# Attention in a vision tower: weighted values of both head halves in one PSUM bank, TensorE alternating between the halves

**Trace summary.** One profiled execution on the slowest core, in us unless ns is written; L12 is line 12 of the kernel. 1 busy time (PEld: TensorE's weight loads), 2 busy tenths in 40 slices (PEclk: granted clock), 3 DMA queues, 4 the chain that ended last, 5 costly groups with the idle time before them and its releaser, 6 DMA issues.

```text
span 614.4 us, 10596 instructions
## 1 busy us (share of the span) xinstructions
PE 522.6 (85%) x2872; PEld 335.9 (55%) x2873; DVE 325.5 (53%) x930; ACT 223.9 (36%) x504; POOL 309.0 (50%) x525
## 2 busy tenths in 40 slices
PE   6599979989873189999999992767799899989996
PEld 4384434489753146666656652333344798735654
DVE  0136869957796712222222221688679676664443
ACT  0003456634652022232222320232467345754441
POOL 0016977757493213233233321366666565558885
PEclk9699979969995579999999997699789799979999
DMA  4369800000011311111111211241000000000000
GB/s 160 107 215 420 344 1 2 0 1 1 3 46 36 73 32 43 44 51 37 49 47 39 51 34 41 70 135 33 0 2 1 1 1 1 2 1 21 18 22 20
DMA packets 15571, 33.81 MB, mean 55 GB/s; under 512 B 4184, under 2 KB 9287, under 8 KB 14390
## 3 DMA queue, kind: packets, MB, share of 16 engines
q1 hardware_dynamic: 13046, 26.62, 12.3%
q0 software_dynamic: 2496, 6.85, 3.9%
HBM read 27.58 MB, written 5.88 MB: 54 GB/s over the span
## 4 chain that ended last, share of the span: by engine, by line
PE 63%; DVE 12%; issue 8%; POOL 7%; DMA 4%; SPq 3%; ACT 2%; DVEq 1%; POOLq 0%; ACTq 0%
PE psum L1504 20%; PE psum L1528 10%; PE psum L608 6%; PE psum L750 6%; PE psum L313 4%; PE psum L731 3%; PE psum L478 3%; PE psum L1513 3%; SPq L256 2%; DMA scr<-expert_outputs 2%; PE psum L833 2%; DVE work L572 2%; DVE work L553 2%; POOL rstd L408 2%; PE psum L1498 1%
## 5 line engine op out<-in xcount | busy, mean ns | idle before, releaser
L1504 PE MATMUL psum<-w_gu,work 128*128 (+1 forms) x296 | 144.5, 613 | 2.1 <-ACT work L1337 2.1
L1504 PEld LDWEIGHTS psum<-w_gu,work 128*128 128x128 f32 (+1 forms) x296 | 53.5, 192 | 45.9 <-issue 42.3
L1301 POOL DMA_INDIRECT expert_outputs<-work,dst_u x26 | 25.7, 987 | 95.1 <-DVE work L1405 55.7
L1528 PE MATMUL psum<-w_dn,work 128*128 (+1 forms) x296 | 70.1, 380 | 0.8 <-ACT work L1361 0.8
L1434 DVE SCALAR_TENSOR_TENSOR work<-psum,work 128x512 f32<-128x512 f32 x26 | 19.5, 751 | 87.6 <-PE psum L1504 87.6
L553 POOL TENSOR_TENSOR work<-work,headmask_sb 128x296 f32<-128x296 f32 x66 | 51.9, 814 | 23.3 <-ACT work L523 23.3
L478 PE MATMUL psum<-wqkv_sb,work 128*111 128x512 f32 (+1 forms) x176 | 62.8, 503 | 0.3 <-ACT work L437 0.3
L1361 ACT ACTIVATE work<-psum 128x512 f32<-128x512 f32 (+1 forms) x37 | 21.5, 581 | 106.7 <-PE psum L1513 106.7
L1528 PEld LDWEIGHTS psum<-w_dn,work 128*128 128x128 f32 (+1 forms) x296 | 52.3, 186 | 8.1 <-issue 1.5
L608 PE MATMUL psum<-work 128*37 128x296 f32 x264 | 54.2, 454 | 2.4 <-DVE work L553 2.3
L716 POOL TENSOR_TENSOR work<-v_all,imgmask_sb 111x256 f32<-111x256 f32 x66 | 38.5, 612 | 21.6 <-PE psum L750 21.6
(11 more groups left out here) (168 smaller groups left out, 941.6 us busy)
## 6 DMA issues: line engine op xcount, KB each, us to landing
w_gu<-gate_up SPq DMA_DIRECT2D x9, 1024.0 KB, 16.1
w_dn<-down SPq DMA_DIRECT2D x9, 512.0 KB, 17.2
w_gu<-patches SPq DMA_DIRECT2D x11, 333.0 KB, 3.0
scr<-expert_outputs SPq DMA_DIRECT2D x10, 222.0 KB
wqkv_sb<-wqkv SPq DMA_DIRECT2D x2, 768.0 KB, 5.9
expert_inputs<-scr SPq DMA_DIRECT2D x11, 111.0 KB
out<-work SPq DMA_DIRECT2D x10, 111.0 KB
w_gu<-tok_w SPq DMA_DIRECT2D x2, 384.0 KB, 4.1
```

The costliest lines, as they stand in the source:

```text
L1301: pool.indirect_dma_start(ys_d[:, :], bass.IndirectOffsetOnAxis(dst_u[:, i:i + 1], 0), yv[s], None).then_inc(ys[s], 16)
L1504: mm = T.matmul(b_[0:R, :], xT[s][:, c * R:(c + 1) * R], gu[:, ds(e * (4 * FF) + c * 2 * FF + o, FF)], start=c == 0, stop=c == 1)
L1528: mm = T.matmul(yb[0:R, 0:D], hT[:, c * R:(c + 1) * R], dn[:, ds(e * (4 * D) + c * D, D)], start=c == 0, stop=c == 3)
```

**Timings so far.**

| | us |
|---|---|
| measured, median of 3 (lowest, highest) | 613.29 (608.26, 615.4) |
| profiled execution, span | 614.4 |
| TensorE busy / VectorE / GpSimd / ScalarE | 522.6 / 325.5 / 309.0 / 223.9 |
| scores matmuls, L608, 264 records, sum of durations as listed | 54.2 |
| value matmuls, L750, 704 records | 40.9 |
| transposes of the exponentials, L731, 176 records | 25.1 |
| GpSimd products for the value blocks, L716, 66 | 38.5 |

**Reference program.**

```python
def _L0_attn_ref(x, Wq, Wk, Wv, Wo):
    ...
    scores = jnp.einsum('bhqd,bhkd->bhqk', q, k) / jnp.sqrt(jnp.asarray(dk, jnp.float32))
    causal_mask = jnp.arange(s)[None, :] > jnp.arange(s)[:, None]
    scores = jnp.where(causal_mask, -jnp.inf, scores)
    weights = jax.nn.softmax(scores, axis=-1)
    out = jnp.einsum('bhqk,bhkd->bhqd', weights, v)
    out = out.transpose(0, 2, 1, 3).reshape(b, s, h * dk)
    return jnp.einsum('bsi,oi->bso', out, Wo)
```

**Patch.** In C both halves now write one bank, `f` = 1 at partitions 64 to 100, and the matmuls go head by head through both halves. One reciprocal and one scaling over 101 partitions take the place of two over 37 each. VectorE sets the 32 partitions 32 to 63 of both output banks to 1 at the start of C, where it cleared two 111x768 staging tiles. D copies 101x384 in place of 37x768 and does three transposes per tile in place of six. In B the loops over half and image change places, and TensorE waits for both halves' blocks ahead of the first matmul.

```diff
@@ -601,9 +601,10 @@
                         T.matmul(sbank(s, b)[:, 0:HH * Q], selq_sb[:, :], causal_sb[:, :],
                                  start=True, stop=False, skip_group_check=True)
                     pe.wait_ge(bla, base + t + 1)
-                    for f, blocks in ((0, bl0), (1, bl1)):
-                        pe.wait_ge(blocks, base + t + 1)
-                        for b in range(G):
+                    pe.wait_ge(bl0, base + t + 1)
+                    pe.wait_ge(bl1, base + t + 1)
+                    for b in range(G):
+                        for f in range(2):
                             k0 = (f * G + b) * HH * Q
                             mm = T.matmul(sbank(s, b)[f * HALF:f * HALF + Q, 0:HH * Q],
                                           qkT[s][:, f * W + b * Q:f * W + (b + 1) * Q],
@@ -618,16 +619,16 @@
             take = area()
             prT = [take(W, HH * 128) for _ in range(2)]
             vblk = [take(W, H * VW) for _ in range(2)]
-            rc = [take(Q, HH * G) for _ in range(2)]
-            ex, pt, pte0, pte1, vb_, pv0, pv1, rc0, rc1, oe0, oe1, vone = (
-                shared(x) for x in ("c_exp", "c_transposed", "c_prT0", "c_prT1", "c_vblock", "c_out0",
-                                "c_out1", "c_recip0", "c_recip1", "c_scaled0", "c_scaled1", "c_ones"))
-            pte, pvd, rcd, oed = (pte0, pte1), (pv0, pv1), (rc0, rc1), (oe0, oe1)
+            rc = [take(SR, HH * G) for _ in range(2)]
+            ex, pt, pte0, pte1, vb_, pv, rcd, oed, vone = (
+                shared(x) for x in ("c_exp", "c_transposed", "c_prT0", "c_prT1", "c_vblock", "c_out",
+                                "c_recip", "c_scaled", "c_ones"))
+            pte = (pte0, pte1)
             clr = shared("d_clear")
             take = area(C_COLS)
-            on = [take(W, G * D) for _ in range(2)]
+            on = [take(SR, G * 128) for _ in range(2)]
             tpb = lambda s, f: bank[2 * s + f]
-            ob = lambda s, f: bank[4 + 2 * s + f]
+            ob = lambda s: bank[4 + s]
 
             def b_over(eng):
 
@@ -636,27 +637,27 @@
             def copy_prT(eng, fn, t, s, f):
                 eng.wait_ge(pt, base + t + 1)
                 if later(t, 2):
-                    eng.wait_ge(pv1, base + t - 1)
+                    eng.wait_ge(pv, base + t - 1)
                 n3 = lambda a: a.rearrange("p (h q) -> p h q", q=128)[:, :, 0:SR]
                 fn(n3(prT[s][:, f * 512:(f + 1) * 512]), n3(tpb(s, f)[0:W, :])).then_inc(pte[f], 1)
 
-            def blocks(t, s, f):
-
-                return ob(s, f)[0:Q, 0:HH * VW].rearrange("p (h b d) -> p h b d", h=HH, b=G)
-
-            def recip(dve, t, s, f):
-                dve.wait_ge(pvd[f], base + t + 1)
-                if later(t, 1):
-                    dve.wait_ge(oed[f], base + t)
-                V.reciprocal(rc[f].rearrange("p (h b) -> p h b", h=HH),
-                             blocks(t, s, f)[:, :, :, DK]).then_inc(rcd[f], 1)
-
-            def scale(dve, t, s, f):
-                dve.wait_ge(rcd[f], base + t + 1)
-                o4 = scr[0:Q, ds(t * SCR, G * D)].rearrange("p (b h d) -> p h b d", b=G, d=DK)
-                V.tensor_tensor(o4[:, f * HH:(f + 1) * HH, :, :], blocks(t, s, f)[:, :, :, 0:DK],
-                                rc[f].rearrange("p (h b) -> p h b", h=HH).unsqueeze(3).broadcast_to([Q, HH, G, DK]),
-                                ALU.mult).then_inc(oed[f], 1)
+            def blocks(s):
+
+                return ob(s)[0:SR, 0:HH * VW].rearrange("p (h b d) -> p h b d", h=HH, b=G)
+
+            def recip(dve, t, s):
+                dve.wait_ge(pv, base + t + 1)
+                if later(t, 2):
+                    dve.wait_ge(oed, base + t - 1)
+                V.reciprocal(rc[s].rearrange("p (h b) -> p h b", h=HH),
+                             blocks(s)[:, :, :, DK]).then_inc(rcd, 1)
+
+            def scale(dve, t, s):
+                dve.wait_ge(rcd, base + t + 1)
+                o4 = scr[0:SR, ds(t * SCR, G * 128)].rearrange("p (b h d) -> p h b d", b=G, d=DK)
+                V.tensor_tensor(o4, blocks(s)[:, :, :, 0:DK],
+                                rc[s].rearrange("p (h b) -> p h b", h=HH).unsqueeze(3).broadcast_to([SR, HH, G, DK]),
+                                ALU.mult).then_inc(oed, 1)
 
             act_copy = lambda o, i: A.activation(o, i, ACT.Copy)
             dve_copy = lambda o, i: V.tensor_copy(o, i)
@@ -686,17 +687,15 @@
                 b_over(dve)
                 dve.wait_ge(sbd, base + NT)
                 for s in range(2):
-                    V.memset(on[s], 0.0).then_inc(clr, 1)
+                    V.memset(ob(s)[HALF // 2:HALF, 0:HH * VW], 1.0).then_inc(clr, 1)
                 copy_prT(dve, dve_copy, 0, 0, 1)
 
                 def body(t, s, k):
-                    recip(dve, t, s, 0)
                     if exists(t + 1, NT):
                         copy_prT(dve, dve_copy, t + 1, 1 - s, 1)
+                    recip(dve, t, s)
                     dve.wait_ge(ex, base + t + 1)
-                    scale(dve, t, s, 0)
-                    recip(dve, t, s, 1)
-                    scale(dve, t, s, 1)
+                    scale(dve, t, s)
                 over(dve, NT, body, head=2, tail=1)
 
             @part("gpsimd")
@@ -711,7 +710,7 @@
 
                 def body(t, s, k):
                     if later(t, 2):
-                        pool.wait_ge(pv1, base + t - 1)
+                        pool.wait_ge(pv, base + t - 1)
                     for b in range(G):
                         ins = P.tensor_tensor(v4(s)[:, :, b, 0:DK],
                                               v_all[:, ds(t * D, D)].rearrange("p (h d) -> p h d", d=DK),
@@ -734,6 +733,7 @@
                 turn(0, 0)
                 pe.wait_ge(vone, L + 1)
                 pe.wait_ge(sbd, base + NT)
+                pe.wait_ge(clr, 2 * L + 2)
 
                 def body(t, s, k):
                     if exists(t + 1, NT):
@@ -741,15 +741,15 @@
                     pe.wait_ge(vb_, base + t + 1)
                     pe.wait_ge(pte0, base + t + 1)
                     pe.wait_ge(pte1, base + t + 1)
-                    for f in range(2):
-                        if later(t, 2):
-                            pe.wait_ge(oed[f], base + t - 1)
-                        for hd in range(HH):
+                    if later(t, 2):
+                        pe.wait_ge(oed, base + t - 1)
+                    for hd in range(HH):
+                        for f in range(2):
                             p0 = hd * 128 + f * HALF
                             v0 = (f * HH + hd) * VW
-                            mm = T.matmul(ob(s, f)[0:Q, hd * VW:(hd + 1) * VW], prT[s][:, p0:p0 + Q],
-                                          vblk[s][:, v0:v0 + VW], start=True, stop=True)
-                        mm.then_inc(pvd[f], 1)
+                            mm = T.matmul(ob(s)[f * HALF:f * HALF + Q, hd * VW:(hd + 1) * VW],
+                                          prT[s][:, p0:p0 + Q], vblk[s][:, v0:v0 + VW], start=True, stop=True)
+                    mm.then_inc(pv, 1)
                 over(pe, NT, body, head=2, tail=1)
 
 
@@ -761,8 +761,7 @@
 
             def c_over(eng):
 
-                eng.wait_ge(oe0, base + NT)
-                eng.wait_ge(oe1, base + NT)
+                eng.wait_ge(oed, base + NT)
 
             @part("gpsimd")
             def _(pool):
@@ -786,15 +785,12 @@
 
             @part("scalar")
             def _(act):
-                act.wait_ge(clr, 2 * L + 2)
-
                 def fix(t, s):
                     if later(t, 2):
                         act.wait_ge(ot, base + t - 1)
-                    A.activation(on[s][0:Q, :], scr[0:Q, ds(t * SCR, G * D)], ACT.Copy).then_inc(ond, 1)
+                    A.activation(on[s], scr[0:SR, ds(t * SCR, G * 128)], ACT.Copy).then_inc(ond, 1)
                 for t in range(2):
-                    act.wait_ge(oe0, base + t + 1)
-                    act.wait_ge(oe1, base + t + 1)
+                    act.wait_ge(oed, base + t + 1)
                     fix(t, t)
                 c_over(act)
 
@@ -802,7 +798,9 @@
                     act.wait_ge(ot, base + t + 1)
                     if later(t, 2):
                         act.wait_ge(wod, base + t - 1)
-                    A.activation(oT[s], otb[s][:, 0:2 * W], ACT.Copy).then_inc(ote, 1)
+                    A.activation(oT[s].rearrange("p (f b q) -> p f b q", f=2, b=G),
+                                 otb[s][:, 0:G * 128].rearrange("p (b f q) -> p f b q", b=G, f=2)[:, :, :, 0:Q],
+                                 ACT.Copy).then_inc(ote, 1)
                     if exists(t + 2, NT):
                         fix(t + 2, s)
                 project["scalar"] = body
@@ -813,13 +811,9 @@
                     pe.wait_ge(ond, base + t + 1)
                     if later(t, 2):
                         pe.wait_ge(ote, base + t - 1)
-                    for f in range(2):
-                        for b in range(G):
-
```

(7 more changed lines are left out.)

**Effect.** Run time went up by 0.99%.

The changed kernel takes 618.62 us (median of ten runs, 614.48 to 619.79), the kernel before 612.81 us (ten runs, 608.26 to 615.4): a ratio of 1.0099, 95% interval 1.0072 to 1.0126. It is slower by one per cent; 598 us was forecast. The profiled execution after has a span of 616.9 us, against 614.4 us.

What follows compares the result with a forecast made beforehand. It took attention's third stage to be bound by TensorE. About 10.6 us there, under 2 from scores, about 1 from the clear and 1.5 from projection made 15 us off 613.3: 598 us, 8 in 10 between 590 and 608.

Steps and rivals of the forecast that it cites:

- Passes of the two halves run side by side: Attention's third stage: alternating partition halves lets nearly all value passes go in pairs, about 0.8 us in place of 1.59.
- A period near 1.95 us, 10.6 us off in all: Attention's third stage: each tile's period falls 0.59 us, about 10.6 us over nine steady tiles in two layers.
- Under 2 us from pairing the scores, 1 us from the smaller clear of VectorE: Scores: some 0.13 us per tile, limited by VectorE, together under 2 us; clearing less before the value passes: about 1 us.
- Projection of layer 1, 1.5 us: Layer 1's projection, TensorE busy 14.84 of 15.00 us: three of six transposes vanish, an estimated 1.5 us saved.
- The other side: two halves of one bank serialise: Scores lose their overlap, about 0.8 us per tile, for some 625 us; slower by over 1% was given 0.07.

**Why the prediction was wrong.**

The main cause: TensorE runs the whole stage of the value passes at 1.2 GHz in the changed kernel. It waits for 3.1 us at the entry, and the clock falls to 0.50 there, as it also did before, around two shorter waits. Before, unpaired passes (2.87 us of a 4.6 us period) were followed by a rise to 1.00 within two to three tiles. Paired passes (1.51 us of a 3.26 us period) were not, in any of the eleven tiles of either layer of the profile, though the trace shows TensorE busy all the time. The period went from 2.54 to 3.26 us instead of to 1.95, and the stage from 30.0 and 29.3 us to 32.0 and 32.0. Two comparisons show it. With filler matmuls at the entry, so that the stage begins at 2.4 GHz, the changed kernel took 594.4 us and the stage 18.5 us; the kernel before with the same filler took 615.5 us. And with the value passes put back to one half after the other, and nothing else changed, the clock came back in both layers, after one tile and after four, and the kernel took 610.6 us (the changed kernel 618.6).

Point by point:

- *Passes of the two halves run side by side.* Right: 32 passes took 0.86 us in place of 1.59 at 2.4 GHz (0.8 was forecast) and 1.51 in place of 2.87 at 1.2 GHz. The Trainium skill, "TensorEngine Tiling (Array Packing)", Key Properties, says that tiles of the array work independently of one another and can run matmuls in parallel; the trace agrees, with 1.59 us become 0.86.
- *A period near 1.95 us, 10.6 us off in all.* This is the step that failed. The sum took transposes (0.95 us) and passes (0.8 us) from rows at a granted clock of 1.00, and carried that clock over to a kernel whose TensorE work it had just halved. At 0.50 the same terms are 1.75 and 1.51 us. The rest of the mechanism was sound: with the clock held by the filler, the period was 1.81 us at first and some 1.88 later, when GpSimd's products, forecast at 1.76 us per tile, stood on the chain. Before the change a stretch of the stage already read a clock of 0.97, and its first tiles ran at 0.50; that was the sign to ask what brings the clock back.
- *Under 2 us from pairing the scores, 1 us from the smaller clear of VectorE.* Right in sum by luck: 2.0 and 1.3 us in the two layers. The scores gave more, 2.3 and 2.0 us. (The working did not add up either: 0.13 us per tile is 2.9 us over 22 tiles.) The 12 records of a tile's scores span 1.69 us, 2.22 before, and VectorE ends the gain, as forecast: steady tiles are 3.01 us apart in layer 0, 3.16 before. The clear did shrink, from 1.50 to 0.83 us, but nothing came back. TensorE now waits for it before the second tile's transposes, which used to run beside it, and the way from VectorE's last scores work to the first value pass became 0.3 and 0.6 us longer.
- *Projection of layer 1, 1.5 us.* Measured 1.5: 28.3 to 26.8 us. The same stage in layer 0 was forecast unchanged and took 2.9 us more (61.1 to 64.0). There TensorE runs ahead and then waits, and the clock falls about 11 us after the last value pass; before, about 26 us after it. The stretches of the changed kernel show it:

```profile
162.00:165.00 3.00, 2.74 (x17) 1.93 (x15) 2.93 (x17) 1.17 (x3) 2.46 (x7) 1.00 0.00 0
165.00:168.00 3.00, 1.16 (x7) 0.85 (x8) 2.93 (x16) 1.43 (x4) 2.84 (x7) 0.94 0.03 8
168.00:171.00 3.00, 3.00 (x13) 2.28 (x11) 2.86 (x13) 1.31 (x5) 2.77 (x7) 0.50 0.16 48
```

  With the value passes half by half, with them issued twice, or with the transposes of the exponentials issued twice, the clock fell as early (11 to 13 us in) and the stretch took 64.1, 63.9 and 64.0 us. With the filler ahead of the value passes it fell some 24 us in, and the stretch took 60.2. With the output projection issued twice the clock held for 36 us, and the stretch took 68.0 us with the added work. So the early fall goes with the 3 us in all four profiles that show it; that it alone costs them was not isolated. Nor is the waiting alone what makes the clock fall: with the filler TensorE was nearly as idle at that point, 0.36 of 1.5 us busy for 0.28 in the changed kernel, and the clock held:

```profile
156.62:158.12 1.50, 0.36 (x4) 0.37 (x5) 1.47 (x8) 0.39 (x1) 1.42 (x4) 1.00 0.00 0
```

- *The other side: two halves of one bank serialise.* Did not happen, as the passes' times show. The time did end on the other side, by a way the prediction did not name.

My next theory, that paired passes occupy too little of the period to keep the clock at all, fell too: entered at 2.4 GHz they kept it to the end. What the runs support is that the level of the paired passes depends on where the stage starts. Which property of the work lifts the clock stays open: passes half by half and passes issued twice lifted it in both layers (twice the paired passes: after one tile, 604.8 us in all), the stage's transposes issued twice in one layer of two, and only after six tiles.

**What to carry to other kernels.**

When a change makes TensorE's work cheaper, look up the granted clock of the stage's first tiles, not only of its steady ones: a clock that falls at an entry and rises later may stay low once the work behind it is changed, as it did here. Cost the stage at both levels (here 1.81 and 3.26 us per tile) before trusting the sum. Matmuls placed into a wait ahead of a stage can be worth more than they take: 14 us of 128x512 filler took the changed kernel from 618.6 to 594.4 us, and gave nothing in the kernel before, whose clock came back by itself (615.5 us with and without). Finding a sum nearly right is no proof of its terms: the scores and the clear came to 3.3 us for a forecast of 3, each by another way than forecast.

**What the runs showed of the hardware.**

- TensorE can be busy by every record for 30 us on end and stay at the lower of its two levels: granted 0.50 from 126 to 156 us after the change. The same instructions, entered at 1.00, ran at 1.00 for 18.5 us. The Trainium skill, "TensorE: Matmul & The Clock Gate", Part 1, says that the throttled state is the default and that activity releases it; here 30 us of full records were not followed by a release, so a busy row alone does not tell that a release will come.
- More work made the kernel faster: 64 paired passes per tile in place of 32 took it from 618.6 to 604.8 us.
- Float32 matmuls with 37 output columns overlap when they write partitions 0 to 36 and 64 to 100 of one bank: scores records started in pairs, so that the 12 of a tile span 1.69 us in place of 2.22. Window, length, busy (records in flight) and clock of the scores matmuls after, where the same view before the change began with one record in flight:

```profile
95.92:96.01 0.09, 0.03 (x2) 1.00 0.00 0
...
96.46:96.55 0.09, 0.09 (x4) 1.00 0.00 0
...
97.54:97.63 0.09, 0.09 (x2) 1.00 0.00 0
```
